# Decoder layer: the second half's rows sorted by one-hot products on TensorE, without the trip through DRAM

**Profile.** One profiled execution on the slowest core, in us unless ns is written; L12 is line 12 of the kernel. 1 busy time (PEld: TensorE's weight loads), 2 busy tenths in 40 slices (PEclk: granted clock), 3 DMA queues, 4 the chain that ended last, 5 costly groups with the idle time before them and its releaser, 6 DMA issues.

```text
span 513.3 us, 11360 instructions
## 1 busy us (share of the span) xinstructions
PE 486.2 (95%) x3222; PEld 431.3 (84%) x3222; DVE 384.8 (75%) x977; ACT 286.7 (56%) x804; POOL 202.1 (39%) x248
## 2 busy tenths in 40 slices
PE   6899999999999999999999999989998999888897
PEld 6689999999999999998998998779876677677675
DVE  6689988888878879879889788687785663344466
ACT  2667666667667657666666574656335555532232
POOL 4418613404404404404405036337026666365550
PEclk9999999999999999999999999999989999999899
DMA  7442211211211201201100994299943466445554
GB/s 189 132 118 58 77 32 32 72 31 31 72 31 32 79 21 42 73 17 52 50 0 1 301 333 145 92 310 306 301 163 104 145 191 200 135 126 159 154 166 164
DMA packets 63269, 60.77 MB, mean 118 GB/s; under 512 B 5552, under 2 KB 60544, under 8 KB 63104
## 3 DMA queue, kind: packets, MB, share of 16 engines
q1 hardware_dynamic: 59024, 49.64, 32.4%
q0 software_dynamic: 3936, 10.55, 7.3%
q10 hardware_dynamic: 272, 0.13, 0.1%
HBM read 47.82 MB, written 20.87 MB: 134 GB/s over the span
## 4 chain that ended last, share of the span: by engine, by line
PE 85%; DVE 5%; issue 3%; POOL 3%; ACT 2%; DMA 1%; another core or an unknown queue 1%; DVEq 0%; SPq 0%; ACTq 0%; POOLq 0%
PE bank L1006 18%; PE bank L1007 17%; PE bank L1008 17%; PE bank L1247 11%; PE bank L1255 6%; PE bank L1087 5%; PE bank L1251 1%; PE bank L1381 1%; PE bank L1012 1%; PE bank L1463 1%; POOL h_row L760 1%; PE bank L1280 1%; PE bank L976 1%; PE bank L1285 1%
## 5 line engine op out<-in xcount | busy, mean ns | idle before, releaser
L720 POOL TENSOR_TENSOR w_lo<-st_c,w_hi 128x512 fp32r<-128x512 f32 x32 | 41.2, 1289 | 175.2 <-ACT w_hi L1476 175.2
L1513 ACT ACTIVATE prob<-bank,nmax 128x256 f32<-128x256 f32 x128 | 59.6, 471 | 74.2 <-DVE nmax L1776 73.7
L1247 PE MATMUL bank<-moe_w,xT 128*128 x252 | 66.9, 389 | 2.1 <-issue 1.1
L1776 DVE TENSOR_REDUCE nmax<-bank 128x2 f32<-128x512 f32 x64 | 44.1, 689 | 23.8 <-PE bank L1008 23.8
L1791 DVE TENSOR_SCALAR prob<-prob,rinv 128x256 f32<-128x256 f32 x128 | 57.6, 492 | 2.3
L1768 DVE SCALAR_TENSOR_TENSOR qk_lo<-bank,b_col,qk_hi 128x512 fp32r<-128x512 f32 x64 | 47.7, 745 | 14.5 <-ACT qk_hi L1505 14.5
L1505 ACT ACTIVATE qk_hi<-bank,b_col 128x512 fp32r<-128x512 f32 x64 | 44.1, 688 | 22.2 <-PE bank L1008 20.9
L1247 PEld LDWEIGHTS bank<-moe_w,xT 128*128 128x128 f32 x252 | 45.8, 192 | 9.1 <-issue 3.5
L1006 PE MATMUL bank<-hT_hi,w_lo 128*128 128x512 f32 x128 | 51.3, 401 | 1.4 <-DVE qk_lo L1768 1.2
L1007 PE MATMUL bank<-hT_lo,w_hi 128*128 128x512 f32 x128 | 50.7, 396 | 0.0
L1008 PE MATMUL bank<-hT_hi,w_hi 128*128 128x512 f32 x128 | 50.5, 394 | 0.0
(11 more groups left out here) (273 smaller groups left out, 1472.0 us busy)
## 6 DMA issues: line engine op xcount, KB each, us to landing
y_dram<-ysb SPq DMA_DIRECT2D x63, 128.0 KB
moe_w<-in_w_gate SPq DMA_DIRECT2D x8, 512.0 KB, 8.3
moe_w<-in_w_up SPq DMA_DIRECT2D x8, 512.0 KB, 7.7
moe_w<-in_w_down SPq DMA_DIRECT2D x4, 1024.0 KB, 8.6
st_c<-in_wq_codes SPq DMA_DIRECT2D x16, 128.0 KB
st_c<-in_wk_codes SPq DMA_DIRECT2D x16, 128.0 KB
st_c<-in_wv_codes SPq DMA_DIRECT2D x8, 256.0 KB
st_c<-in_wo_codes SPq DMA_DIRECT2D x8, 256.0 KB
```

The lines of the kernel that those rows point to most:

```text
L1247: mm = pe.matmul(o, xT_of(kt), w, start=kt == 0, stop=kt == KT - 1)
L1513: ex = act.activation(prob[:, i % 4, qt, :], bS[i % 2][:, qt * S:(qt + 1) * S], ACT.Exp, bias=nmax[:, i % 2, qt:qt + 1], scale=-1.0, accum ...
L1776: dve.tensor_reduce(nmax[:, i % 2, :], bS[i % 2][:, :].rearrange("p (q k) -> p q k", q=2), AX.X, ALU.min).then_inc(v_max, 1)
```

**Starting point.**

- time, median of 3: 518.7 us (517.83 to 518.78)
- profiled execution: 515.0 us, span 513.3 us, granted clock 0.993
- TensorE matmul busy: 486.2 us, 95%
- VectorE, ScalarE, GpSimd busy: 384.8, 286.7, 202.1 us
- last attention product leaves TensorE: 322.66 us
- first half's norm rows on VectorE: 323.25 to 324.63 us
- last attention sum (128x512) on VectorE: 324.55 us, 0.68 us
- second scatter, four issues on GpSimd: 323.10 to 328.02 us
- first routed product on TensorE: 328.03 us
- SyncE starts the experts' weights: 331.62 us
- first routed expert on TensorE: 387.25 us

**Task.**

```python
x = x + attention(layernorm(x))        # 16 heads of 128, weights = fp4 codes * scales
x = x + routed_by_token(layernorm(x))  # 4 matrices ctx[e] (256 x 256), e from the row's token id:
                                       #   z = h @ ctx[e].T;  y = (silu(z) * z) @ ctx[e].T
x = x + moe(layernorm(x))              # 32 experts, top 4 of each row, and a shared expert
```

**Patch.** The first half is still scattered and loaded back. For the second half GpSimd writes, in the last group, a number line and four one-hot matrices `goes_to` (row t of a tile goes to place p); ScalarE copies the rows of `x_acc` to `x_hi`, GpSimd writes the rest to `x_lo`, and TensorE multiplies both by `goes_to`, 16 products each, into two banks of PSUM. VectorE copies the banks to `x_acc` between the first segments. The `keep_warm` products are gone. VectorE does the last attention sum ahead of the first half's norm rows instead of after them.

```diff
--- before.py
+++ after.py
@@ -34,7 +34,6 @@
 NH = T // HALF
 HT = NT // NH
 SEGS = T // NH // P + NROUTE - 1
-WAIT_ROWS, WAIT_COPY = 6, 10
 WAIT_LAST, WAIT_RANKS = 6, 7
 PARTS = 4
 NSEG = NH * SEGS
@@ -311,10 +310,16 @@
         hT_tiles = nc.alloc_sbuf_tensor_at("hT_tiles", [P, NT, 2, KT, P], F32R, offset=arena_at)
         cT_hi = sb("cT_hi", [P, NROUTE, KT, D], F32R)
         cT_lo = sb("cT_lo", [P, NROUTE, KT, D], F32R)
+        room_at = nc.sbuf_base
         room = sb("room", [P, 1280])
+        iota_at = nc.sbuf_base
         iota_s = sb("iota_s", [P, SLOTS, CH], F16)
         arena_end = nc.sbuf_base
         cursor = [arena_at]
+        position = nc.alloc_sbuf_tensor_at("position", [P, HALF], F32, offset=room_at)
+        goes_to = nc.alloc_sbuf_tensor_at("goes_to", [P, HT, HALF], F32R, offset=iota_at)
+        x_hi = nc.alloc_sbuf_tensor_at("x_hi", [P, HT, D], F32R, offset=yg_at[0] + HT * D * 4)
+        x_lo = nc.alloc_sbuf_tensor_at("x_lo", [P, HT, D], F32R, offset=yg_at[0] + (NT + HT) * D * 4)
 
         def later(name, shape, dt=F32):
 
@@ -410,8 +415,9 @@
         p_kind = sem("p_kind")
         p_own, p_bounds, p_dest, p_seg, p_root = sem("p_own"), sem("p_bounds"), sem("p_dest"), sem("p_seg"), sem("p_root")
         t_rank, v_rank, v_sorted = sem("t_rank"), sem("v_rank"), sem("v_sorted")
-        d_xs = [sem(f"d_xs{half}") for half in range(NH)]
-        d_xa = [sem(f"d_xa{t}") for t in range(NT)]
+        d_xs = sem("d_xs")
+        d_xa = [sem(f"d_xa{t}") for t in range(HT)]
+        p_goes, a_xhi, p_xlo, t_sort, v_sort = sem("p_goes"), sem("a_xhi"), sem("p_xlo"), sem("t_sort"), sem("v_sort")
         d_x2, d_xt = sem("d_x2"), sem("d_xt")
         a_copy, t_turn, t_tab = sem("a_copy"), sem("t_turn"), sem("t_tab")
         p_rows = sem("p_rows")
@@ -626,10 +632,9 @@
             for n in range(TILES * SLOTS // T):
                 sp.dma_start(spare[n], a["x"].rearrange("b s d -> (b s) d")).then_inc(d_spare, 16)
 
-            for half in range(NH):
-                sp.wait_ge(d_xs[half], 16 * HT)
-                for t in range(half * HT, (half + 1) * HT):
-                    sp.dma_start(x_acc[:, t, :], xs_dram.rearrange("(t p) d -> t p d", p=P)[t]).then_inc(d_xa[t], 16)
+            sp.wait_ge(d_xs, 16 * HT)
+            for t in range(HT):
+                sp.dma_start(x_acc[:, t, :], xs_dram.rearrange("(t p) d -> t p d", p=P)[t]).then_inc(d_xa[t], 16)
 
             sp.wait_ge(v_w, 4 * G + 1)
             sp.wait_ge(p_seg, 1)
@@ -820,14 +825,29 @@
                 own(pool.tensor_scalar(past_high[:, :, :], past_high[:, :, :], 0.0, None, ALU.is_lt))
                 pool.tensor_tensor(seg_mask[:, :, :], past_low[:, :, :], past_high[:, :, :], ALU.mult).then_inc(p_seg, 1)
 
-            def scatter(half):
+            def scatter():
 
                 pool.wait_ge(p_dest, 1)
-                for t in range(half * HT, (half + 1) * HT):
+                for t in range(HT):
                     if t % 2 == 0:
                         pool.wait_ge(v_w, Plan(G - 1).w_done_count(t // 2, True))
                     pool.indirect_dma_start(out=xs_dram, out_offset=bass.IndirectOffsetOnAxis(ap=dest[:, t:t + 1], axis=0),
-                                            in_=x_acc[:, t, :], in_offset=None).then_inc(d_xs[half], 16)
+                                            in_=x_acc[:, t, :], in_offset=None).then_inc(d_xs, 16)
+
+            def second_half():
+
+                own(pool.iota(position[:, :], pattern=[[1, HALF]], base=0, channel_multiplier=0,
+                              allow_small_or_imprecise_dtypes=True))
+                for t in range(HT):
+                    pool.tensor_scalar(goes_to[:, t, :], position[:, :], spot_1[:, HT + t:HT + t + 1], None,
+                                       ALU.is_equal).then_inc(p_goes, 1)
+
+            def sorted_low():
+
+                for pair in range(2):
+                    pool.wait_ge(a_xhi, pair + 1)
+                    pool.tensor_tensor(x_lo[:, 2 * pair:2 * pair + 2, :], x_acc[:, HT + 2 * pair:HT + 2 * pair + 2, :],
+                                       x_hi[:, 2 * pair:2 * pair + 2, :], ALU.subtract).then_inc(p_xlo, 1)
 
             def constants():
 
@@ -849,6 +869,7 @@
                 g = pl.g
                 if pl.last:
                     places()
+                    second_half()
                 for c in ((WC,) if pl.last else (H0, VC, H1, WC)):
                     ahead = 0 if c == WC else 1
                     prep(c, pl.weights(c, ahead), (g + ahead) * (16 * DMAS[c]) + 16 * DMAS[c], H0 if pl.last else c)
@@ -858,14 +879,14 @@
                         constants()
                         kinds()
                 if pl.last:
-                    scatter(0)
+                    scatter()
                     segments()
 
             for g in range(G):
                 body(Plan(g))
 
 
-            scatter(1)
+            sorted_low()
             ln_root(pool, 1, 1)
             for n in range(PIECES):
                 wait(pool, t_z, min(n + 1, NSEG))
@@ -918,8 +939,10 @@
 
             def statistics(some=tiles):
                 for t in some:
-                    if n == 1:
+                    if (n, half) == (1, 0):
                         dve.wait_ge(d_xa[t], 16)
+                    if (n, half) == (1, 1):
+                        dve.wait_ge(v_sort, 2)
                     dve.bn_stats(bn[:, t, :], src[:, t, :]).then_inc(v_ln, 1)
 
             def variances():
@@ -1173,11 +1196,6 @@
                 pe.reg_load(at[w % 2 * PACK:w % 2 * PACK + PACK],
                             seg_expert[0:1, :, :].rearrange("p h i -> p (h i)")[:, w * PACK:(w + 1) * PACK])
 
-            def keep_warm(n):
-
-                for i in range(n):
-                    pe.matmul(Z_AT[0][:, :], cT_hi[:, 0, 0, 0:P], cT_hi[:, 0, :, :].rearrange("p k d -> p (k d)"), start=True, stop=True)
-
             def kind_part(c, n, kt):
                 e = pe.snap(at[word(n) % STEPS], min_val=0, max_val=(NROUTE - 1) * KT * D)
                 return c[:, :, :, :].rearrange("p e k d -> p (e k d)")[:, bass.ds(e + kt * D, D)]
@@ -1216,9 +1234,28 @@
             pe.wait_ge(p_seg, 1)
             load_kinds(0)
             load_kinds(1)
-            keep_warm(WAIT_ROWS)
+
+            def sort_rows(part, pair):
+
+                for i in range(HT):
+                    if part is x_hi and pair == 0 and i % 2 == 0:
+                        pe.wait_ge(v_w, end.w_done_count(2 + i // 2, True))
+                    for t in (2 * pair, 2 * pair + 1):
+                        mm = pe.matmul(bJ[i // 2][:, i % 2 * D:(i % 2 + 1) * D], goes_to[:, t, i * P:(i + 1) * P], part[:, t, :],
+                                       start=part is x_hi and t == 0 and i % 2 == 0, stop=part is x_lo and t == HT - 1,
+                                       skip_group_check=True)
+                return mm
+
+            pe.wait_ge(p_goes, HT)
+            pe.wait_ge(a_xhi, 1)
+            sort_rows(x_hi, 0)
+            pe.wait_ge(a_xhi, 2)
+            sort_rows(x_hi, 1)
             ln_tensor(pe, 1, 0, ENDS[0])
-            keep_warm(WAIT_COPY)
+            pe.wait_ge(p_xlo, 1)
+            sort_rows(x_lo, 0)
+            pe.wait_ge(p_xlo, 2)
+            sort_rows(x_lo, 1).then_inc(t_sort, 1)
             pe.wait_ge(v_c, NROUTE)
             for n in range(NSEG + 2):
                 if n == 2:
@@ -1578,6 +1615,9 @@
             fetch_table(act, ACT.Sqrt, 1)
             ln_scalar(act, 1, 0)
             fetch_table(act, ACT.Silu)
+            for pair in range(2):
+                act.wait_ge(v_w, end.w_done_count(2 + pair, True))
+                act.copy(x_hi[:, 2 * pair:2 * pair + 2, :], x_acc[:, HT + 2 * pair:HT + 2 * pair + 2, :]).then_inc(a_xhi, 1)
             ln_high(act, 1, 0, ENDS[0])
             tile_at_reg = [act.alloc_register(f"copy{i}") for i in range(STEPS)]
 
@@ -1889,8 +1929,8 @@
             variances()
             last_sum(7, 3)
             reciprocals()
+            last_sum(7, 4)
             rows()
-            last_sum(7, 4)
             dve.wait_ge(t_rw, 1)
             dve.tensor_copy(rwT[:, :, :].rearrange("p k e -> p (k e)"), bank[5][:, 0:KT * NE]).then_inc(v_rw, 1)
             ln_low(dve, 1, 0, ENDS[0])
@@ -1900,6 +1940,11 @@
 
             def beside(n):
 
+                if n == 0:
+                    dve.wait_ge(t_sort, 1)
+                    for pair in range(2):
+                        dve.tensor_copy(x_acc[:, HT + 2 * pair:HT + 2 * pair + 2, :],
+                                        bJ[pair][:, :].rearrange("p (t d) -> p t d", t=2)).then_inc(v_sort, 1)
                 if n == 1:
                     norm[1, 1][0]()
                 if n == 2:
```

**Predicted.** It took TensorE waiting on ScalarE and VectorE chains in the last attention group, and VectorE in the first routed segments, as the limits. 518.7 + 3.5 + 1.2 gave about 523; predicted 523.0 us, range 517.5 to 526.5.

**Effect.** New time over old: 1.0073, so slower.

The kernel after the change takes 524.1 us (median of 5 runs, 522.47 to 525.06) against 518.78 us for the kernel before in the same runs (517.83 to 523.21). The ratio of the two is 1.0073, with a 95% interval of 1.0047 to 1.0098, so the change costs 3.8 us (2.4 to 5.1). The ratio is taken over the executions and isn't the quotient of the two medians, which lie 5.3 us apart; of before's five executions one, at 523.21 us, lies 4.0 us above the next. The two profiled executions lie further apart, 524.1 and 515.0 us, because the profiled execution of before was a quick one. So the two traces are compared stage by stage, not by their spans.

The account below looks back on a forecast made before the run.

Parts of the forecast that it names:

- its two terms, 3.5 and 1.2 us: Loss in the last attention group, 3.5 us, and later end of the first-segment stage, about 1.2 us.
- The one-hot matrices delay the last attention weights: Last attention group: GpSimd's writes take 7 to 10 us, ScalarE loses 3 to 6 us; 3.5 us counted.
- The first segment comes later: First routed segments: sort and PSUM copies added, DMA wait removed, slack between; the stage ends about 1.2 us later.
- the step that gave the reason: First segment: TensorE sorts the high rows ahead of the norm's transposes, about 1.6 us later than before.
- the sort's size: First segment, TensorE: 16 high-row products at 0.12 us, behind two ScalarE copies; about 1.6 us later.
- The removed trip through DRAM is worth little: Mostly beside the first half's segments: VectorE idled for it only 0.71 us here, 0.23 us on the tile before.
- The experts' weights in earlier bring nothing: Experts' weights start some 6 us earlier, but were in long before first use, so no gain.
- The sum: Whole kernel: 518.7 + 3.5 + 1.2, about 523 us.

**Why the prediction was right.**

The forecast was 523.0 us with slower as the likely outcome; measured were 524.1 us, 3.8 us (2.4 to 5.1) slower than before by the ratio. The main cause is that GpSimd wrote the one-hot matrices ahead of the last attention weights: with these writes alone in the kernel before, it was 5.5 us slower (3.4 to 7.7), and with all else of the change kept and only the writes moved one step back, no loss was left that the times can tell (0.2 us, -1.7 to 2.1), while its trace was 2.1 us late at the first routed expert against 5.4 us with the change as made. The prediction had this cause. It missed the fall of TensorE's clock, and it gave the wrong reason for the late first segment. That its two terms, 3.5 and 1.2 us, lie so near the 4.1 and 1.3 us of the traces is in part luck.

- **The one-hot matrices delay the last attention weights: right, and the main cause.** GpSimd was to write them in 7 to 10 us ahead of the multiplication that ScalarE's copy of the weights waits for in order. They took 6.8 us with the number line, 1.56 us for each matrix, just under the 1.6 to 2.3 us that was worked out from a 128-column and a 256-column operation. ScalarE waited 3.14 us, TensorE stalled 2.61 us and went on 2.8 us late, and the sums of the last group came 4.1 us late; 3.5 us was forecast. With these writes alone added to the kernel before, the first routed expert came 3.4 us late. With the writes moved between the two steps of the weights and all else of the change kept, the loss in this group was gone, and the kernel was at 1.0004 of before (0.9968 to 1.0040).
- **What it left out of that term:** behind the stall TensorE's granted clock fell to its lower level for 3.3 us (0.59 and 0.56 in two stretches of 2 us), and products came 0.21 us apart instead of 0.12 us. That is 1.4 us of the 4.1 us. The same stall in the kernel with the writes alone brought no fall, so this part may come or not.
- **The first segment comes later: right, but the step that gave the reason failed.** The prediction put 1.6 us on TensorE sorting the high rows ahead of the norm's transposes. VectorE's first product of the segments came 2.5 us later on top of the first delay, and TensorE waited 0.47 us for norm rows when its high products were done. What held was VectorE: its four norm rows took 3.33 us instead of 1.38 us while GpSimd subtracted the low rows from the same tensor, and the last sum ahead of them took 0.6 us. With GpSimd's subtractions left out the rows took 1.38 us again. The sort on TensorE was the next limit behind it: that run also had the matrices behind the weights, which made the reload of the first half 0.9 us late, and apart from this its first segment was still 1.6 us later than before. So the sort's size was about right, and a longer wait beside it covered it. The Trainium skill, SBUF — State Buffer, section "Who interferes with whom", says that VectorE in its two-port mode and GpSimd lock one pair of ports against each other for a whole instruction, and lists `tensor_scalar`, the operation of the norm rows, among those that can use this mode. The trace agrees with it: two of the four rows took 1.40 and 1.37 us, each as long as the subtraction of 1.35 and 1.34 us that had begun just ahead of it, and the other two took 0.40 us. That it is the ports, no run shows.
- **The removed trip through DRAM is worth little: right.** 0.9 us of VectorE's waiting was counted. From VectorE's first to its last segment product it now takes 0.7 us less, with the copies of 1.28 us in it.
- **The experts' weights in earlier bring nothing: borne out as far as the runs go.** They were issued at 328.90 us against 331.62 us, so 2.7 us earlier, where about 6 us were foretold; counted from GpSimd's row places it is 3.5 us, and without the last group's delay of 4.1 us it would be 7.6 us. In the kernel with the matrices written between the two steps of the weights it is 7.5 us. The weights' first use is at 393.47 us. Between the last segment and the first expert 0.5 us was given back in the trace of the kernel after, where TensorE's clock stayed at 1.00, while in the trace of before it was 0.57 for 4 us. With the matrices between the two steps it fell there too, and nothing was given back, so the weights' earlier start doesn't bring this 0.5 us by itself.
- **The sum:** 3.5 + 1.2 us forecast, 4.1 + 1.3 us in the traces up to the first expert, 3.8 us (2.4 to 5.1) in the times. The 1.2 us was 1.6 us for the sort, 1.3 us for the copies and 0.9 us less for DMA, with something taken off for slack; the 1.3 us was 2.5 us, less 0.7 us in the segments and 0.5 us of the clock. That the two agree is luck. The stretch from the first expert to the end differs by 6 us between profiles (125.8 to 132.1 us), mostly with how quick the profiled execution was, so whether 1 or 2 us come back there stays open.

**What to carry to other kernels.**

Work for an engine that seems idle is judged by what stands behind it in its queue, and by what stands behind that in the next engine's queue: GpSimd was busy for only 40% of the span, and 6.8 us placed one step too early cost more than 3 us; one step later they cost nothing in that stage, though with only 0.1 us to spare. When a wait is removed, look for the operations that take its place beside VectorE's fast ones: a GpSimd operation on SBUF beside them can more than double their time. A gap on TensorE can have a second price in its clock: behind gaps of 1.5 and 2.6 us it fell in some traces and stayed at 1.00 in others. So the order that fills gaps (high rows sorted while the norm is awaited) is worth keeping even where it looks longer.

**What the runs showed of the hardware that was not expected.**

- VectorE's norm row (128x256, float32, SBUF to SBUF) took 0.40 us alone and 1.37 to 1.40 us when a GpSimd subtraction over 128x512 had begun 0.1 us ahead of it; the subtraction itself took 1.34 to 1.35 us, against 1.29 us elsewhere. VectorE paid, GpSimd hardly did.
- A scalar comparison on GpSimd over 128x512 took 1.56 us, longer than a product or difference of two tensors of that size (1.29 to 1.31 us).
- The same stall of 2.6 us on TensorE was followed by 3.3 us at the lower clock in one kernel and by no fall in another. A gap of 1.53 us just ahead of the sort was followed by a fall in a third kernel and by none in a fourth.
